# Four-head graph attention on one core: count tables added on GpSimd, two heads' shift rows added on TensorE

## The chip, the cores and the metric

The kernel runs on one core of a Trainium2 chip. The metric is the device time of one execution in microseconds (us), as the median of several runs. Engines are named as in the profile: PE is TensorE (PEld its weight loads), ACT is ScalarE, DVE is VectorE, POOL is GpSimd, SP is SyncE, which here only issues DMAs. "L2074" is line 2074 of the kernel before.

## The reference

The program is a long chain of graph and expert layers on 2500 nodes. The change touches one of them: the attention with four heads inside the third expert layer, whose result only decides which experts a node takes. With `h` the projected nodes and loops added to the 131072 edges:

```python
a_src = (h * att_src).sum(-1)
a_dst = (h * att_dst).sum(-1)
e = jax.nn.leaky_relu(a_src[src] + a_dst[dst], negative_slope=0.2)
e_max = jax.ops.segment_max(e, dst, num_segments=M)
ee = jnp.exp(e - e_max[dst])
denom = jax.ops.segment_sum(ee, dst, num_segments=M)
alpha = ee / (denom[dst] + 1e-16)
msg = h[src] * alpha[:, :, None]
agg = jax.ops.segment_sum(msg, dst, num_segments=M)
```

## The kernel before, in words

The edges are held as dense tables of counts, 2500 by 2500, in HBM: how often source s points to destination d. There are two such tables (`pairs2`), because GpSimd built them with two independent chains of scattered adds; the true count is their sum. The attention is then dense. For a tile of 125 sources (partitions) and a chunk of 500 destinations (columns) the four heads' scores are formed, put through exp, multiplied by the counts, and multiplied on PE with the source tile's values. There are 5 chunks (`NC`) of 20 tiles (`T`), so 100 tiles, numbered n, in the functions `l2j_sp`, `l2j_pe`, `l2j_act` and `l2j_dve` (L1902 to L2083). One stage, called the loop below.

The leaky relu is written as a maximum of two shifted lines, so that a score less its column's maximum is max(r1[d] + 0.8 a_src[s], r2[d]) and the remaining 0.2 a_src[s] is the bias of the exp. The rows r1 and r2 stand in `ROWS`, one row of 2500 per head, the same in all partitions. They are spread there from columns by matmuls (`spread_row`, L1584, four matmuls and an ACT copy per 500 columns). The rows of a chunk are made while the chunk before is worked on, one in every second tile (`row_at`, L1908).

Per tile n, before the change:

- SP loads 125 by 500 counts from each of the two tables into `J_IN[n % 3]` (four DMAs, L1921). The load into a buffer waits for `l2j_counted`, which PE gives once it has read the buffer's last contents (L1931).
- PE, `count` (L1936): an identity matmul for each of the two tables adds them in a PSUM bank. Each float32 matmul is two passes in the trace, so this is four entries of L1941.
- DVE, `score` (L2060): for heads 0 to 2 one instruction each, max(row r1 + column, row r2), both rows read from SBUF (L2068).
- Head 3 goes another way: ACT forms relu(row + column) (`rectify`, L2017, L2023), and PE adds the shift row r2 to it in PSUM (`fourth`, L1974): a bfloat16 matmul of ones with three bfloat16 parts of r2 (L1982), then an identity matmul of the relu (L1985).
- ACT takes exp of the four heads (L2047), heads 0 to 2 from SBUF and head 3 from PSUM.
- DVE, `prob` (L2071): one instruction over all four heads, min(exp, 1) times the counts, which it reads from PSUM, once for all heads (L2074).
- PE, `values` (L1945): four matmuls with 32 columns of weights each (eight passes of L1951).

The order on each engine is written out by hand. PE: for each n, `fourth(n+1)`, `count(n+1)`, then a transposition or a row when one is due, then `values(n)`. ACT: exp of heads 0 to 2, then `rectify(n+1)`, then exp of head 3, then a row's copy. DVE: `score(n+1)`, then `prob(n)`. Scores have three buffers (`J_E`), so `score(n)` waits for `values(n-3)`. Before the loop, eight rows are made for the first chunk (L1988), and SP has issued the loads of the first three tiles (L2628), which it does in the short stage before, between two barriers of all engines (`stage_end`, L171; `idle(sp)`, L2630). When chunk 1 begins, SP also issues a load of 2.4 MB for a later stage (`outs_ahead`, L1930). POOL's program ends with `pairs_pool` (L2647); it does nothing in the loop.

Of the kernel before, what the change touches and what calls it, by code (L numbers as in the profile page):

```python
# [51 lines left out]
          "gathered", "codes_ready", "l2j_rect", "l2j_fourth", "outs_loaded", "l3e_w", "l3e_rows", "l2h_blocks", "l2m_blocks", "l2j_at", "l3a_at", "params_loaded", "ahead_loaded", "edge_added", "sum_kept", "edge_coded")  # L52


def build(nc, a, out):
    ctx = ExitStack()
    with ctx:
# [1659 lines left out]
        def shifts_dve(dve, s, heads):  # L1717
# [15 lines left out]
            if heads == 4:  # L1733
                rest = C20[0][:]
                st.step(dve.tensor_copy(PARTS_4[:, :, 0], r2[:, :, 3]))
                st.step(dve.tensor_tensor(rest, r2[:, :, 3], PARTS_4[:, :, 0], ALU.subtract))
                st.step(dve.tensor_copy(PARTS_4[:, :, 1], rest))
                st.step(dve.tensor_tensor(rest, rest, PARTS_4[:, :, 1], ALU.subtract))
                st.go(dve.tensor_copy(PARTS_4[:, :, 2], rest))
# [162 lines left out]
        J_IN = [[flat(WORK, (2 * u + c) * CH, CH) for c in range(2)] for u in range(3)]  # L1902
        J_E = [flat(WORK, 6 * CH + u * 4 * CH, 4, CH)[0:P] for u in range(3)]
        J_OUT = flat(WORK, 18 * CH, CH)
        COUNT_BANKS, OUT_BANKS, BACK_BANK, ROW_BANK, FOURTH_BANKS = (0, 1), (2, 3), 4, 5, (6, 7)
# [15 lines left out]
        def l2j_load(sp, n):  # L1921
            c, t = n // T, n % T
            for table, to in zip(pairs2, J_IN[n % 3]):
                spread(sp, f"l2j_at{n % 3}", to, rows_of(table)[t:t + 1, :, c * CH:(c + 1) * CH]
                       .rearrange("t p n -> p (t n)"))

        def l2j_sp(sp):
            for n in range(3, NC * T):
                if n == T:
                    outs_ahead(sp)  # L1930
                sp.wait_ge(sem("l2j_counted"), n - 2)  # L1931
                l2j_load(sp, n)
            stage_end(sp)

        def l2j_pe(pe):
            def count(n):  # L1936
                pe.wait_ge(sem(f"l2j_at{n % 3}"), 2 * LOADED * (n // 3 + 1))
# [25 lines left out]
            def row(r):  # L1963
                if r >= 3:
                    pe.wait_ge(sem("l2j_row"), r - 2 if r < J_ROWS else r)
                if r % J_ROWS < J_ROWS - 1:
                    ins = spread_row(pe, shift_rows(4), row_of(r), row_bank(r))
                else:
                    for j in range(4):
                        ins = pe.matmul(PS[0:3, row_bank(r), j * P:(j + 1) * P], PARTS_4[:, 4 * (r // J_ROWS) + j, :],  # L1970
# [3 lines left out]
            def fourth(n):  # L1974
# [15 lines left out]
            count(0)  # L1990
            fourth(0)
            for n in range(NC * T):
                if n + 1 < NC * T:
                    fourth(n + 1)
                    count(n + 1)
# [8 lines left out]
        def l2j_act(act):  # L2004
# [12 lines left out]
            def rectify(n):  # L2017

                c, t = n // T, n % T
                if n >= 3:  # L2020
                    act.wait_ge(sem("l2j_used"), n - 2)
                act.wait_ge(sem("l2j_row"), J_ROWS * (c + 1))
                act.activation(J_E[n % 3][:, 3, :], ROWS[0:P, 3, c * CH:(c + 1) * CH], ACT.Relu,  # L2023
                               bias=GAT[2][:, t, 3:4]).then_inc(sem("l2j_rect"), 1)

            def row(r):
                act.wait_ge(sem("l2j_spread"), r + 1)
                if r % J_ROWS < J_ROWS - 1:
                    ins = keep_row(act, shift_rows(4), row_of(r), row_bank(r))
                else:  # L2030
                    c = r // J_ROWS
                    ins = act.activation(SHIFT_4[:, c * CH:(c + 1) * CH], PS[0:3, row_bank(r), 0:CH], ACT.Copy)
# [5 lines left out]
            for n in range(NC * T):  # L2038
                c, t = n // T, n % T
                for h in range(4):  # L2040
                    if h == 3 and n + 1 < NC * T:
                        rectify(n + 1)
                    if h == 3:
                        act.wait_ge(sem("l2j_fourth"), n + 1)
                    else:
                        act.wait_ge(sem("l2j_score"), 3 * n + h + 1)
                    act.activation(J_E[n % 3][:, h, :], J_E[n % 3][:, h, :] if h < 3 else PS[0:P, FOURTH_BANKS[n % 2], 0:CH],  # L2047
# [10 lines left out]

        def l2j_dve(dve):
            def score(n):  # L2060
# [6 lines left out]
                for h in range(3):  # L2067
# [3 lines left out]
            def prob(n):  # L2071
# [3 lines left out]
                                         PS[0:P, COUNT_BANKS[n % 2], 0:CH].unsqueeze(1).to_broadcast([P, 4, CH]),  # L2075
# [518 lines left out]
        def _(sp):  # L2594
# [33 lines left out]
            for n in range(3):  # L2628
# [150 lines left out]
```

## Time and profile before

| | us |
|---|---|
| median of 3 runs | 6096.5 |
| lowest and highest run | 6087.1 to 6108.18 |
| the profiled execution, its own time | 6115.51 |
| its span in the trace | 6113.7 |
| PE busy in the span | 5047.5 (83%) |
| DVE busy | 3758.0 (61%) |
| ACT busy | 1631.6 (27%) |
| POOL busy | 3028.9 (50%) |

The span is the time from the first to the last instruction of the execution that was profiled. That execution was 0.3% longer than the median of the runs. Shares of busy time are means over many stages with different limits. The loop of the change is the stretch from about 4150 to 4591 us, 7% of the span, in which POOL is idle.

### The profile page before, as it was taken

How to read it: one execution, taken by the hardware profiler on the slowest of the kernel's cores; microseconds unless marked ns; L12 is line 12 of the kernel's file. 1: busy time of each engine (PE TensorE's matmuls, PEld its weight loads, DVE VectorE, ACT ScalarE, POOL GpSimd, SP SyncE). 2: the span in 40 equal slices, each digit the busy share in tenths (PEclk: the TensorE clock that was granted, in tenths of full speed). 3: DMA queues.
4: the chain of work that ended last, by engine and by line, in shares of the span. 5: the costliest groups of instructions: out<-in, count | busy, mean ns of one | idle time of the engine just before them, and what ended most of it. 6: DMA issues, size and time to landing. Idle time of an engine off the chain costs nothing.

```text
span 6113.7 us, 70740 instructions
## 1 busy us (share of the span) xinstructions
PE 5047.5 (83%) x23777; PEld 2996.6 (49%) x23777; DVE 3758.0 (61%) x7236; ACT 1631.6 (27%) x2765; POOL 3028.9 (50%) x2051
## 2 busy tenths in 40 slices
PE   5766666655889898989667979788996999999999
PEld 3444444434445575557556756683333333222266
DVE  6798668876676602120234521598996998777744
ACT  2111111112122201220122211126772002666522
POOL 5777888888888887887877877000000000000000
PEclk8878777777899998998888879889998999999999
DMA  7767666665444596559799967894443110222200
GB/s 188 154 137 141 122 126 118 129 102 66 6 11 18 11 123 42 16 7 116 80 178 108 95 40 77 157 187 115 115 115 74 29 29 28 82 80 82 80 11 28
DMA packets 558595, 523.47 MB, mean 86 GB/s; under 512 B 263641, under 2 KB 489874, under 8 KB 557159
## 3 DMA queue, kind: packets, MB, share of 16 engines
q1 hardware_dynamic: 295560, 427.91, 31.5%
q0 software_dynamic: 261696, 90.13, 24.0%
q8 instruction: 166, 2.72, 0.2%
q14 instruction: 145, 1.19, 0.1%
q10 hardware_dynamic: 1028, 1.52, 0.1%
HBM read 365.58 MB, written 153.75 MB: 85 GB/s over the span
## 4 chain that ended last, share of the span: by engine, by line
PE 59%; DVE 12%; DMA 8%; SPq 7%; issue 7%; POOL 6%; ACT 1%; DVEq 0%; ACTq 0%; POOLq 0%; PEldq 0%
SPq L188 7%; PE PS L2427 6%; PE PS L1057 6%; PE PS L1448 5%; PE PS L2264 5%; PE PS L1029 5%; DVE MXS L2305 4%; DMA WORK<-x_table,WORK 3%; PE PS L1766 3%; PE PS L1040 3%; POOL sums L822 3%; PE PS L1941 3%; DVE XT L545 2%; DVE ROWS L545 2%; PE PS L1254 2%
## 5 line engine op out<-in xcount | busy, mean ns | idle before, releaser
L760 POOL DMA_INDIRECT pairs<-PAIR_CNT,PAIR_IDX x1364 | 2149.5, 1576 | 502.7 <-issue 461.7
L545 DVE SCALAR_TENSOR_TENSOR XT<-PS,ROWS 128x1024 f32<-128x1024 f32 (+1 forms) x704 | 694.2, 1050 | 164.6 <-PE PS L515 164.2
L822 POOL DMA_INDIRECT sums<-WORK,XT x340 | 531.0, 1562 | 176.4 <-issue 97.3
L2498 DVE SCALAR_TENSOR_TENSOR WORK<-WORK 125x1000 f32<-125x1000 f32 x400 | 462.3, 1198 | 152.3 <-ACT WORK L2466 151.6
L632 PE MATMUL PS<-WORK,IDENT 125*125 125x256 f32 x680 | 275.2, 494 | 273.6 <-DMA WORK<-x_table,WORK 273.2
L2264 PE MATMUL PS<-ROWS 32*125 32x500 f32 x3200 | 450.8, 633 | 29.0 <-DVE MXS L2305 19.4
L2305 DVE TENSOR_REDUCE MXS<-PS 125x4 f32<-125x2000 f32 x200 | 438.8, 2236 | 22.6 <-PE PS L2285 18.6
L515 PE MATMUL PS<-ROWS 128*128 128x512 bf16 x768 | 266.8, 472 | 215.4 <-DVE XT L545 157.7
L2466 ACT ACTIVATE WORK<-PS 125x1000 f32<-125x1000 f32 x400 | 380.0, 1002 | 239.1 <-PE PS L2415 239.1
L675 ACT ACTIVATE WORK<-PS 125x256 f32<-125x256 f32 x340 | 131.0, 385 | 1162.4 <-PE PS L632 1162.4
L1057 PE MATMUL PS<-WORK 128*125 128x256 f32 x1760 | 409.8, 388 | 3.7 <-ACT WORK L1126 3.7
L809 POOL DMA_INDIRECT WORK<-x_table,WORK x340 | 342.7, 1008 | 128.1 <-issue 87.2
L1705 DVE CUSTOM_DVE_ANT_0 ROWS<-ROWS 125x1250 f32<-125x1250 f32 x200 | 281.1, 1459 | 195.8 <-ACT ROWS L1691 195.3
L1029 PE MATMUL PS<-XT,WORK 128*128 128x500 f32 x880 | 394.0, 591 | 6.1 <-ACT WORK L1126 2.6
L1162 DVE SCALAR_TENSOR_TENSOR X<-PS,G,X 125x256 f32<-125x256 f32 x280 | 122.9, 480 | 443.8 <-PE PS L1057 443.4
L1057 PEld LDWEIGHTS PS<-WORK 128*125 128x125 f32 x1760 | 339.4, 193 | 91.1 <-issue 36.9
L1671 PE MATMUL PS<-IDENT,WORK 125*125 125x125 f32 x1920 | 260.3, 305 | 127.7 <-ACT ROWS L1691 70.2
L1448 PE MATMUL PS<-Y,WORK 125*125 x1600 | 355.0, 385 | 10.3 <-DMA WORK<-pairs 10.3
L1448 PEld LDWEIGHTS PS<-Y,WORK 125*125 125x125 f32 x1600 | 305.2, 191 | 64.6 <-issue 17.7
L632 PEld LDWEIGHTS PS<-WORK,IDENT 125*125 125x125 f32 x680 | 148.1, 237 | 362.3 <-DMA WORK<-x_table,WORK 339.5
L1671 PEld LDWEIGHTS PS<-IDENT,WORK 125*125 125x125 f32 x1920 | 254.4, 220 | 133.9 <-issue 87.8
L527 DVE SCALAR_TENSOR_TENSOR ROWS<-PS,WORK,XT 125x500 f32<-125x500 f32 x340 | 230.7, 736 | 139.8 <-PE PS L505 139.7
(352 smaller groups left out, 8032.4 us busy)
## 6 DMA issues: line engine op xcount, KB each, us to landing
WORK<-pairs SPq DMA_DIRECT2D x400, 218.8 KB
pairs<-ROWS SPq DMA_DIRECT2D x75, 976.6 KB, 7.2
WORK<-pairs SPq DMA_DIRECT2D x48, 1093.8 KB
WORK<-pairs SPq DMA_DIRECT2D x80, 546.9 KB
pairs<-PAIR_CNT,PAIR_IDX POOLq DMA_INDIRECT x1364
WORK<-pairs SPq DMA_DIRECT2D x40, 382.8 KB
XT<-pairs SPq DMA_DIRECT2D x12, 1093.8 KB
mask_t<-ROWS SPq DMA_DIRECT2D x40, 273.4 KB
```

The source lines that it names most:

```text
L188: sp.dma_start(dst[lanes], src[lanes], allow_slow_non_contiguous=True).then_inc(sem(name), 16)
L545: dve.scalar_tensor_tensor(junk[:, slot:slot + width // SUPER, :].rearrange("p a n -> p (a n)"), PS[:, bank + (0 if both else h):bank + (2 ...
L632: pe.matmul(PS[0:P, 2 + k % 2, 0:D], IDENT[0:P, 0:P], GATH[0:P, k % 8, :], start=False, stop=True).then_inc(sem("edge_added"), 1)
L760: pool.indirect_dma_start(table, bass.IndirectOffsetOnAxis(idx[:, n:n + 1], 0), cnt[:, n:n + 1], None, compute_op=ALU.add).then_inc(sem(do ...
L822: pool.indirect_dma_start(sums[c], bass.IndirectOffsetOnAxis(SROW[:, k:k + 1], 0), SUMMED[:, k % 8, :], None, compute_op=ALU.add).then_inc ...
L1029: ins = pe.matmul(PS[:, m, 0:CH], w1[:, k, m * 128:(m + 1) * 128], XT[:, k, c * CH:(c + 1) * CH], start=k == 0, stop=k == 1)
L1057: ins = pe.matmul(PS[0:P, 6 + j // 2, (j % 2) * D:(j % 2 + 1) * D], h, w3[:, k, :], start=k == 0, stop=k == kk - 1)
L1448: ins = pe.matmul(sums_of(j), TABLE_IN[u][0:P, j * P:(j + 1) * P], Y256[:, ds(i * TABLES + u, 1), :], start=False, stop=False, skip_group_ ...
L1671: ins = pe.matmul(PS[0:P, 3 * b + j // 4, j % 4 * P:(j % 4 + 1) * P], bufs[m % len(bufs)][c][0:P, j, b * P:(b + 1) * P], IDENT[0:P, 0:P], ...
L2264: ins = pe.matmul(PS[0:P, banks[g], 0:CH], HT[group(g), m, t * P:(t + 1) * P], HT[group(g), m, c * CH:(c + 1) * CH], start=True, stop=last)
L2305: dve.tensor_reduce(MXS[:, at:at + G4], PS[0:P, b:b + G4, 0:CH], AX, ALU.max).then_inc(sem("l3m_read"), 1)
L2498: dve.scalar_tensor_tensor(E3[q % 8], E3[q % 8], 1.0, A3[n % 4][0:P].unsqueeze(1).to_broadcast([P, 2, CH]), ALU.min, ALU.mult).then_inc(se ...
```

## The change

Three things move, and a few buffers with them.

1. The two tables of counts are added by POOL, in place in SBUF, in `J_IN[n][0]`; `prob` reads the counts there and no more from PSUM. `count` on PE is gone.
2. Head 2 goes the way of head 3: `rectify` forms two heads, `sums` on PE adds two shift rows (two matmuls of ones, two identity matmuls), exp reads two heads from PSUM. DVE's `score` forms two heads.
3. Of the eight rows of a chunk, six instead of seven are spread, and two instead of one are made as bfloat16 parts.

`J_IN` has four buffers instead of three, and the load into one waits for `l2j_prob` of the tile that used it. The PSUM banks of the counts now hold head 2.

```diff
-        J_IN = [[flat(WORK, (2 * u + c) * CH, CH) for c in range(2)] for u in range(3)]
-        J_OUT = flat(WORK, 18 * CH, CH)
-        COUNT_BANKS, OUT_BANKS, BACK_BANK, ROW_BANK, FOURTH_BANKS = (0, 1), (2, 3), 4, 5, (6, 7)
+        J_NB = 4
+        J_IN = [[flat(WORK, (2 * u + c) * CH, CH) for c in range(2)] for u in range(J_NB)]
+        J_OUT = ROWS[:, 7, 0:CH]
+        SUM_BANKS, OUT_BANKS, BACK_BANK, ROW_BANK = ((0, 1), (6, 7)), (2, 3), 4, 5
...
         def l2j_sp(sp):
-            for n in range(3, NC * T):
+            for n in range(J_NB, NC * T):
                 if n == T:
                     outs_ahead(sp)
-                sp.wait_ge(sem("l2j_counted"), n - 2)
+                sp.wait_ge(sem("l2j_prob"), n - J_NB + 1)
                 l2j_load(sp, n)
...
-            def count(n):
-                pe.wait_ge(sem(f"l2j_at{n % 3}"), 2 * LOADED * (n // 3 + 1))
-                if n >= 2:
-                    pe.wait_ge(sem("l2j_prob"), n - 1)
-                for q in range(2):
-                    ins = pe.matmul(PS[0:P, COUNT_BANKS[n % 2], 0:CH], IDENT[0:P, 0:P], J_IN[n % 3][q][0:P],
-                                    start=q == 0, stop=q == 1)
-                ins.then_inc(sem("l2j_counted"), 1)
...
-                if r % J_ROWS < J_ROWS - 1:
+                if r % J_ROWS < J_ROWS - 2:
...
-                pe.matmul(PS[0:P, FOURTH_BANKS[n % 2], 0:CH], ONES_3[:, 0:P], SHIFT_4[:, c * CH:(c + 1) * CH],
-                          start=True, stop=False)
-                pe.wait_ge(sem("l2j_rect"), n + 1)
-                pe.matmul(PS[0:P, FOURTH_BANKS[n % 2], 0:CH], IDENT[0:P, 0:P], J_E[n % 3][:, 3, :],
-                          start=False, stop=True).then_inc(sem("l2j_fourth"), 1)
+                for q in range(2):
+                    pe.matmul(PS[0:P, SUM_BANKS[n % 2][q], 0:CH], ONES_3[:, 0:P], SHIFTS[:, q, c * CH:(c + 1) * CH],
+                              start=True, stop=False)
+                for q in range(2):
+                    pe.wait_ge(sem("l2j_rect"), 2 * n + q + 1)
+                    pe.matmul(PS[0:P, SUM_BANKS[n % 2][q], 0:CH], IDENT[0:P, 0:P], J_E[n % 3][:, 2 + q, :],
+                              start=False, stop=True).then_inc(sem("l2j_summed"), 1)
...
-                act.activation(J_E[n % 3][:, 3, :], ROWS[0:P, 3, c * CH:(c + 1) * CH], ACT.Relu,
-                               bias=GAT[2][:, t, 3:4]).then_inc(sem("l2j_rect"), 1)
+                for h in (2, 3):
+                    act.activation(J_E[n % 3][:, h, :], ROWS[0:P, h, c * CH:(c + 1) * CH], ACT.Relu,
+                                   bias=GAT[2][:, t, h:h + 1]).then_inc(sem("l2j_rect"), 1)
...
-                    if h == 3 and n + 1 < NC * T:
+                    if h == 2 and n + 1 < NC * T:
                         rectify(n + 1)
...
+        def l2j_pool(pool):
+
+            for n in range(NC * T):
+                pool.wait_ge(sem(f"l2j_at{n % J_NB}"), 2 * LOADED * (n // J_NB + 1))
+                pool.tensor_tensor(J_IN[n % J_NB][0][0:P], J_IN[n % J_NB][0][0:P], J_IN[n % J_NB][1][0:P], ALU.add
+                                   ).then_inc(sem("l2j_counted"), 1)
...
-                for h in range(3):
+                for h in range(2):
...
-                                         PS[0:P, COUNT_BANKS[n % 2], 0:CH].unsqueeze(1).to_broadcast([P, 4, CH]),
+                                         J_IN[n % J_NB][0][0:P].unsqueeze(1).to_broadcast([P, 4, CH]),
...
-            for n in range(3):
+            for n in range(J_NB):
                 l2j_load(sp, n)
...
             pairs_pool(pool)
+            l2j_pool(pool)
```

In the stage before the loop, `shifts_dve` (L1717) makes the bfloat16 parts for two heads with the same five instructions, on 125 by 40 elements instead of 125 by 20, after a wait for one exp of ACT; that stage lasts from 4135.5 to 4140.5 us.

## Rows read from the trace of the kernel before

**Rows 1.** Busy us by stretch: length, PE, PEld, DVE, ACT, POOL; clock; DMA share, GB/s.
```profile
4340.00:4440.00 100.00, 100.00 (x419) 39.52 (x418) 94.89 (x92) 77.33 (x125) 0.00 (x0) 1.00 0.42 116
4529.00:4586.00 57.00, 57.00 (x213) 18.86 (x212) 57.00 (x57) 46.05 (x71) 0.00 (x0) 1.00 0.39 109
```
**Rows 2.** PE in order of time: start us, us, line, operation; a tile without and one with a row.
```profile
4281.01 0.42 PE L1982 MATMUL PS<-Y 3*125 3x500 bf16 x1
4281.36 1.10 PE L1985 MATMUL PS<-WORK,IDENT 125*125 125x500 f32 x2
4282.30 1.84 PE L1941 MATMUL PS<-WORK,IDENT 125*125 125x500 f32 x4
4284.07 1.05 PE L1951 MATMUL PS<-WORK,Y 125*32 125x500 f32 x8
4285.05 0.42 PE L1982 MATMUL PS<-Y 3*125 3x500 bf16 x1
...
4289.95 0.42 PE L1982 MATMUL PS<-Y 3*125 3x500 bf16 x1
```
**Rows 3.** DVE in order of time, in the stretch without rows.
```profile
4531.07 2.24 DVE L2074 SCALAR_TENSOR_TENSOR WORK<-WORK,PS 125x2000 f32<-125x2000 f32 x1
4533.22 2.04 DVE L2068 SCALAR_TENSOR_TENSOR WORK<-ROWS,GAT 125x500 f32<-125x500 f32 x3
4535.17 2.24 DVE L2074 SCALAR_TENSOR_TENSOR WORK<-WORK,PS 125x2000 f32<-125x2000 f32 x1
```
**Rows 4.** ACT in order of time at the loop's first tiles.
```profile
4154.41 0.66 ACT L2047 ACTIVATE WORK<-PS,GAT 125x500 f32<-125x500 f32 x1
4154.97 1.91 ACT L2047 ACTIVATE WORK<-WORK,GAT 125x500 f32<-125x500 f32 x3
4156.78 0.70 ACT L2023 ACTIVATE WORK<-ROWS,GAT 125x500 f32<-125x500 f32 x1
```
**Rows 5.** ACT in order of time, the copy of a spread row.
```profile
4287.11 0.58 ACT L1593 ACTIVATE ROWS<-PS 125x500 f32<-125x500 f32 x1
```
**Rows 6.** One line of DVE: L2498, two inputs in SBUF, 125 by 1000.
```profile
L2498 DVE SCALAR_TENSOR_TENSOR WORK<-WORK x400: 1191/1198/1202, 5161.3 to 5787.4; 125x1000 f32<-125x1000 f32 x134
```
**Rows 7.** POOL's memsets at the start of the program.
```profile
L798 POOL MEMSET ROWS<- x1: 2704/2704/2704, 0.8 to 0.8; 125x3125 f32 x1
L802 POOL MEMSET WORK<- x1: 924/924/924, 5.4 to 5.4; 1x1000 f32 x1
```
**Rows 8.** POOL and DVE in order of time in an earlier stage.
```profile
3136.04 1.46 DVE L1705 CUSTOM_DVE_ANT_0 ROWS<-ROWS 125x1250 f32<-125x1250 f32 x1 [6.48 <-ACT ROWS L1691]
...
3136.62 2.30 POOL L760 DMA_INDIRECT pairs<-PAIR_CNT,PAIR_IDX  x1 [0.31 <-issue]
```
**Rows 9.** POOL and DVE in order of time in another earlier stage.
```profile
3300.10 1.06 DVE L1812 SCALAR_TENSOR_TENSOR WORK<-WORK 125x875 f32<-125x875 f32 x1
...
3300.70 1.88 POOL L760 DMA_INDIRECT pairs<-PAIR_CNT,PAIR_IDX  x1 [0.30 <-issue]
```
**Rows 10.** Groups in 3600 to 3710 us, DVE with one input in PSUM.
```profile
L760 POOL DMA_INDIRECT pairs<-PAIR_CNT,PAIR_IDX x57 | 87.9, 1542 | 22.9 <-issue 16.8 <-DMA pairs<-PAIR_CNT,PAIR_IDX 6.1
L1289 DVE TENSOR_TENSOR ROWS<-PS,ROWS 125x512 f32<-125x512 f32 x16 | 11.1, 692 | 124.5 <-PE PS L1254 124.5
```
**Rows 11.** SP, PE and DVE in order of time around the loop's start.
```profile
4136.75 3.73 SPq L188 DMA_DIRECT2D WORK<-pairs  x9
...
4141.02 8.98 PE L1588 MATMUL PS<-IDENT,GAT 125*125 125x125 f32 x56 [17.14 <-SPq L178]
...
4155.10 2.24 DVE L2074 SCALAR_TENSOR_TENSOR WORK<-WORK,PS 125x2000 f32<-125x2000 f32 x1
```
**Rows 12.** DVE in order of time at the loop's end.
```profile
4587.45 2.24 DVE L2074 SCALAR_TENSOR_TENSOR WORK<-WORK,PS 125x2000 f32<-125x2000 f32 x1 [0.84 <-PE PS L1941]
```
**Rows 13.** SP and PE in order of time around the early load.
```profile
4225.80 3.89 SPq L188 DMA_DIRECT2D XT<-outs_e  x2
...
4243.37 3.70 PE L1941 MATMUL PS<-WORK,IDENT 125*125 125x500 f32 x4 [4.75 <-DMA WORK<-pairs]
```

More of the change, by code:

```diff
@@ L1725, in shifts_dve @@
                 st.wait()
-                st.go(dve.tensor_scalar(r1[:, :, 3:4], dst[:, :, 3:4], 0.8, None, ALU.mult))
+                st.go(dve.tensor_scalar(r1[:, :, 2:4], dst[:, :, 2:4], 0.8, None, ALU.mult))
             st.go(dve.scalar_tensor_tensor(r2, dst, 0.2, mx, ALU.mult, ALU.subtract))
@@ L1733, in shifts_dve @@
             if heads == 4:
[L1734 to L1739, printed above, removed]
+                rest = GAT[7][:, :, 0:2]
+                dve.wait_ge(sem(s + "_own_out"), 1)
+                st.step(dve.tensor_copy(PARTS[:, :, :, 0], r2[:, :, 2:4]))
+                st.step(dve.tensor_tensor(rest, r2[:, :, 2:4], PARTS[:, :, :, 0], ALU.subtract))
+                st.step(dve.tensor_copy(PARTS[:, :, :, 1], rest))
+                st.step(dve.tensor_tensor(rest, rest, PARTS[:, :, :, 1], ALU.subtract))
+                st.go(dve.tensor_copy(PARTS[:, :, :, 2], rest))
             scaled_dve(dve, st, heads)
@@ L1897, in l2f_norm_act @@
             stage_end(act)
-        J_IN = [[flat(WORK, (2 * u + c) * CH, CH) for c in range(2)] for u in range(3)]
-        J_E = [flat(WORK, 6 * CH + u * 4 * CH, 4, CH)[0:P] for u in range(3)]
-        J_OUT = flat(WORK, 18 * CH, CH)
-        COUNT_BANKS, OUT_BANKS, BACK_BANK, ROW_BANK, FOURTH_BANKS = (0, 1), (2, 3), 4, 5, (6, 7)
+        J_NB = 4
+        J_IN = [[flat(WORK, (2 * u + c) * CH, CH) for c in range(2)] for u in range(J_NB)]
+        J_E = [flat(WORK, (2 * J_NB + u * 4) * CH, 4, CH)[0:P] for u in range(3)]
+        J_OUT = ROWS[:, 7, 0:CH]
+        SUM_BANKS, OUT_BANKS, BACK_BANK, ROW_BANK = ((0, 1), (6, 7)), (2, 3), 4, 5
         J_ROWS, ROW_LAG = 8, 3
@@ L1922, in l2j_load @@
             c, t = n // T, n % T
-            for table, to in zip(pairs2, J_IN[n % 3]):
-                spread(sp, f"l2j_at{n % 3}", to, rows_of(table)[t:t + 1, :, c * CH:(c + 1) * CH]
+            for table, to in zip(pairs2, J_IN[n % J_NB]):
+                spread(sp, f"l2j_at{n % J_NB}", to, rows_of(table)[t:t + 1, :, c * CH:(c + 1) * CH]
                        .rearrange("t p n -> p (t n)"))
         def l2j_sp(sp):
-            for n in range(3, NC * T):
+            for n in range(J_NB, NC * T):
                 if n == T:
                     outs_ahead(sp)
-                sp.wait_ge(sem("l2j_counted"), n - 2)
+                sp.wait_ge(sem("l2j_prob"), n - J_NB + 1)
                 l2j_load(sp, n)
@@ L1969, in row, with sums @@
                     for j in range(4):
-                        ins = pe.matmul(PS[0:3, row_bank(r), j * P:(j + 1) * P], PARTS_4[:, 4 * (r // J_ROWS) + j, :],
+                        ins = pe.matmul(PS[0:3, row_bank(r), j * P:(j + 1) * P],
+                                        PARTS[:, 4 * (r // J_ROWS) + j, r % J_ROWS - J_ROWS + 2, :],
                                         IDENT_Y[:, 0:P], start=True, stop=True)
                 ins.then_inc(sem("l2j_spread"), 1)
-            def fourth(n):
+            def sums(n):
                 c = n // T
@@ L1981, in fourth @@
                     pe.wait_ge(sem("l2j_row"), J_ROWS * (c + 1))
[L1982 to L1986 removed]
+                for q in range(2):
[5 more added lines that the diff above has]
+                              start=False, stop=True).then_inc(sem("l2j_summed"), 1)
             for r in range(J_ROWS):
                 row(r)
[L1990 to L1991 removed]
+            sums(0)
             for n in range(NC * T):
                 if n + 1 < NC * T:
[L1994 to L1995 removed]
+                    sums(n + 1)
                 if n >= T and n % T == 3:
@@ L2031, in row @@
                     c = r // J_ROWS
-                    ins = act.activation(SHIFT_4[:, c * CH:(c + 1) * CH], PS[0:3, row_bank(r), 0:CH], ACT.Copy)
+                    ins = act.activation(SHIFTS[:, r % J_ROWS - J_ROWS + 2, c * CH:(c + 1) * CH],
+                                         PS[0:3, row_bank(r), 0:CH], ACT.Copy)
                 ins.then_inc(sem("l2j_row"), 1)
```

20 lines of the change are left out of this document (10 added, 10 removed).

## The prediction

> **What bounds the kernel now.** I first read busy time by stretch. Between 4340 and 4440 us PE is busy for all of the 100 us, at a granted clock of 1.00, while DVE has 95, ACT 77 and POOL nothing; in the last chunk, where no rows are spread, PE and DVE are both busy throughout [rows 1]. So two engines are at their limit, and the order of time gives the two limits. On PE [rows 2] a tile without a row takes 4285.05 - 4281.01 = 4.04 us: ones 0.35, the fourth head's sum 0.94, the four passes of the counts 1.77, values 0.98. The next tile, which makes a row, takes 4289.95 - 4285.05 = 4.90, so a row costs 0.86. On DVE [rows 3] a tile takes 4535.17 - 4531.07 = 4.10: 2.15 from the start of `prob` to the next score and 1.95 for three scores, 0.65 each. PE sets the pace where rows alternate, (4.04 + 4.90) / 2 = 4.47, and DVE where there are none. The first `prob` starts at 4155.10 [rows 11] and the last, 99 tiles later, at 4587.45 [rows 12]: 432.35 us, 4.37 per tile. That number the change has to beat.
>
> **PE.** `count` goes (-1.77); one matmul of ones (0.35) and one sum (0.94) come: 4.04 - 1.77 + 1.29 = 3.56 per tile, 4.42 with a spread row. 24 tiles have one then (28 before); the eight rows of parts are four short bfloat16 matmuls each and cost little.
>
> **ACT.** One relu comes, and one exp moves from SBUF to PSUM. Steps from start to start [rows 4]: an exp from PSUM 0.56, three exps from SBUF 1.81, so 0.60 each; a relu reads SBUF as they do, and I take 0.60. Six instructions: 2 x 0.60 + 2 x 0.60 + 2 x 0.56 = 3.52, and at most 0.58 more, 4.10, with a row's copy [rows 5]. ACT was covered by PE; it now stands beside PE.
>
> **DVE's own work.** One score goes (-0.65). `prob` reads the counts from SBUF instead of PSUM. The nearest rows are `prob` itself, 2.24 us for 2000 elements with one input in PSUM [rows 3], and L2498, the same operation with both inputs in SBUF, 1.198 for 1000 [rows 6]. The difference, 1.04 for 1000 elements, leaves 0.16 fixed in either, so the source changes nothing. DVE: 2.15 + 2 x 0.65 = 3.45.
>
> If that were all, three engines would stand at about 3.5, and the loop would gain some 0.5 us per tile. It is not all.
>
> **The add on POOL, and what it shares with DVE.** The trace of before has no two-input POOL instruction, so I bound it. Two memsets give POOL's rate for one stream: (2704 - 924) / (3125 - 1000) = 0.84 ns per element and 0.09 us fixed [rows 7]. An add moves three streams, two in and one out. All at once, 500 elements take 0.42 + 0.09 = 0.51 us; two steps take 0.92, three one after the other 1.34. I take 1.13, the middle of the upper two, because two reads at once is the least likely, and keep 0.51 and 1.34 as ends.
>
> Alone on its engine that would be hidden: POOL is idle in the loop and works up to four tiles ahead. But other stages show POOL waiting for DVE. POOL's scattered add reads its indices from SBUF. Between 3600 and 3710 us, where DVE's instructions have one input in PSUM, 57 of them have a mean of 1.54 us [rows 10]. At 3136.62 one takes 2.30, 0.76 more, up to 3137.38; DVE was then in an instruction with two SBUF inputs (a row and a mask) that ended at 3137.50 [rows 8]. At 3300.70 one takes 1.88, 0.34 more, up to 3301.04; DVE's instruction with two SBUF inputs ended at 3301.16 [rows 9]. Both times POOL was let go 0.12 before DVE's recorded end. So a POOL instruction that reads SBUF waits until a DVE instruction with two SBUF inputs is done. In the loop after the change every DVE instruction is of that kind: the scores were, and `prob` becomes one, because its counts move from PSUM to SBUF.
>
> What these rows don't show is the other direction, DVE waiting for POOL, since POOL's reads there are one index per partition. A reader that is locked out while DVE reads needs DVE's gaps; DVE at 3.45 of a 4 us tile leaves too few, the counts come late, and DVE waits for them. Or POOL gets the path between two instructions and DVE's next one stands. Either way the times add: 3.45 + 1.13 = 4.58 us per tile, more than the 4.37 of before, and more than PE and ACT need even with a row, so rows are hidden. Bounds: 3.45 + 0.51 = 3.96 and 3.45 + 1.34 = 4.79, and 0.07 more per tile where POOL breaks the overlap of two DVE instructions, 4.86.
>
> The Trainium skill, "SBUF — State Buffer", section "Who interferes with whom", says the same in both directions: a VectorE instruction with two SBUF inputs contends with a GpSimd instruction that reads SBUF, whichever comes second is blocked for the whole instruction. The trace agrees for one direction, POOL behind DVE [rows 8, 9]. By that rule the sum is the one above; without it, the loop would run at the pace of ACT and PE. The skill's "GPSIMD Engine Reference", section 3.1, gives 4497 ns for an add of 2048 float32 elements; scaled to 500 that is an estimate of 1.10 us, with which a tile would take 4.55 and the loop 3 us less than by my 1.13. No run here shows that figure yet.
>
> **Start, loads and the early load.** Four more DMA issues stand before the barrier: nine take 3.73 us, 0.41 each, and PE starts 0.5 us after the last [rows 11], so the barrier moves by +1.6. One spread row becomes a row of parts, about -0.5. The first `prob` needs eight ACT instructions instead of waiting for six scores, about 0.9 later. Sum: first `prob` +2.0. DVE's instructions in the stage before grow from 20 to 40 elements; SP's issues reach to 0.5 us before PE's start there [rows 11] and cover that, so 0. Loads are released by `prob` instead of `count`, with one more buffer: four tiles ahead instead of three, and nobody waits. The early load stays a bottleneck: SP issues it at 4225.80, right behind the load of tile 19, and PE waited 4.75 us for tile 20 until 4243.37 [rows 13]. That is 19.2 us after the release of tile 19's load, four issues of 0.41 or 1.6 us before 4225.80. After the change it runs from `prob(15)` to `prob(20)`, five tiles less `prob`, 5 x 4.58 - 2.2 = 20.7, against 17.6 + 1.6 + 1.1 for the add: no stall at 4.58, about 4 us at 3.8.
>
> **Sum.** 2.0 + 99 x 4.58 - 432.35 = +23 us. The tail behind the last `prob` is unchanged. All of this is against the profiled execution (6115.5, span 6113.7), which was 19 above the median; I add it to the median, 6096.5 + 23, about 6120. A measurement of this kernel can tell about 0.3%, 18 us, from no change.
>
> **Rivals.**
> *POOL's add costs DVE nothing* (it only waits, or slips into moments in which DVE doesn't read). Then 48 tiles around spread rows run at PE's (3.56 + 4.42) / 2 = 3.99, 16 around rows of parts at ACT's (3.52 + 4.10) / 2 = 3.81, 36 at PE's 3.56, together 381, less one tile 377; with about 4 for the early load that is 2 + 377 + 4 - 432 = -49, so 6048. It decides if DVE is held less than about 0.35 us per tile, the distance from 3.45 to the 3.8 of this mean. For it: DVE's instruction there, beside POOL's, is no longer than its 875 elements ask, 1.06 us [rows 9]. Against it: the add needs at least 0.51 if it only uses DVE's gaps.
> *The add holds DVE only briefly.* If only reads count and two go in 0.7 to 1.07, a tile takes 4.15 to 4.52, which is 19 below to 17 above before: no change that can be told. For it: the two-step price of 0.92 lies in the middle, at 2 + 99 x 4.37 - 432 = +2.
> *PE loses its clock.* At 1.13 of POOL per tile PE is idle for a fifth of the time. After its 4.75 us wait [rows 13] four passes took 3.70 instead of 1.84 [rows 2], the lower of the two levels, 1.2 instead of 2.4 GHz. If gaps of a microsecond did that in every tile, PE would need 2 x 3.56 = 7.1 us, more than DVE's 4.58, and the loop 2 + 99 x 7.1 - 432 = +273, 6370. Against it: the gaps are a quarter of that wait.
> *The change does not relieve PE.* Excluded: what goes (1.77) is more than what comes (1.29).
>
> **Chances and numbers.** Serialised with 1.07 us or more: 0.54, predicted 6120, up to 6096.5 + 2 + 99 x 4.86 - 432 = 6147. Brief hold: 0.26, 6078 to 6114. No hold, or one of 0.5 to 0.7: 0.18, 6048 to 6078. Clock: 0.02. The range from 6075 to 6150 takes in the first two, and leaves 0.20 out. Faster 0.18, same 0.26, slower 0.56.
>
> **What would show it.** Right: L2074 and L2068 stand start to start at about 4.58 per tile, with DVE busy or held all the time; POOL's adds start only near the end of a DVE instruction, or DVE's instructions behind them are late or long; PE has about 1 us of idle time per tile, put down to DVE. PE's tile adds up to 3.56 and ACT's to 3.52. Wrong: PE or ACT without gaps and a tile under 4.1; POOL's add well under 0.7 us; or a granted clock below 1.00 in the loop.

## The result, and the profile after

Both kernels were run twelve times. The kernel after took 6118.3 us (median, 6108.0 to 6126.7), the kernel before 6088.9 us (6082.7 to 6108.2). The means, 6118.0 and 6092.5, have a ratio of 1.0042, 95% interval 1.0031 to 1.0053. The kernel after is slower by 0.42%, or 25.6 us, inside the range and on the side that had the largest chance.

The profiled execution after took 6114.6 us, almost the same as the one of before, 6115.5. That equality misleads: the stages ahead of the loop happened to run 24 us shorter in the execution after. So I compare the loop itself, as the prediction did, from the first `prob` to the last [rows 11, 12]. First the one-line view of `prob` after: count, durations in ns (least, median, most), first and last start.

```profile
L2077 DVE SCALAR_TENSOR_TENSOR WORK<-WORK x100: 2226/2229/3275, 4132.1 to 4584.5; 125x2000 f32<-125x2000 f32 x100
```

From 4132.08 to 4584.50 is 452.42 us, 4.57 per tile, against 432.35 and 4.37 before: +20.1. The first `prob` comes 20.81 us after the stage's first instruction on DVE, against 19.57 before: +1.2. Together +21.3.

Busy time by stretch after (columns as in [rows 1]):

```profile
4250.00:4350.00 100.00, 84.43 (x368) 29.75 (x368) 94.64 (x65) 85.27 (x141) 37.20 (x22) 0.98 0.37 106
```

PE, busy all the time before [rows 1], is down to 84 of 100 us, ACT is at 85, and DVE at 95 is the engine with the least room. But busy time of DVE now holds time in which it stands. DVE and POOL in order of time, in the stretch in which rows alternate:

```profile
4346.80 2.24 DVE L2077 SCALAR_TENSOR_TENSOR WORK<-WORK 125x2000 f32<-125x2000 f32 x1 [0.63 <-ACT WORK L2043]
4348.96 2.37 DVE L2071 SCALAR_TENSOR_TENSOR WORK<-ROWS,GAT 125x500 f32<-125x500 f32 x2
4351.25 2.23 DVE L2077 SCALAR_TENSOR_TENSOR WORK<-WORK 125x2000 f32<-125x2000 f32 x1
4353.40 2.37 DVE L2071 SCALAR_TENSOR_TENSOR WORK<-ROWS,GAT 125x500 f32<-125x500 f32 x2
4356.12 2.24 DVE L2077 SCALAR_TENSOR_TENSOR WORK<-WORK 125x2000 f32<-125x2000 f32 x1 [0.35 <-ACT WORK L2043]
4358.28 2.37 DVE L2071 SCALAR_TENSOR_TENSOR WORK<-ROWS,GAT 125x500 f32<-125x500 f32 x2
4360.57 2.23 DVE L2077 SCALAR_TENSOR_TENSOR WORK<-WORK 125x2000 f32<-125x2000 f32 x1
...
4347.76 2.38 POOL L2059 TENSOR_TENSOR WORK<-WORK 125x500 f32<-125x500 f32 x1 [2.12 <-DMA WORK<-pairs]
4353.18 1.41 POOL L2059 TENSOR_TENSOR WORK<-WORK 125x500 f32<-125x500 f32 x1 [3.04 <-DMA WORK<-pairs]
```

Each pair of scores takes 2.37. The same pair takes 1.38 where no add meets it, in this stretch of the same loop in which POOL had no load to work on; and there a tile, start to start, is 4216.45 - 4213.00 = 3.45:

```profile
4213.00 2.23 DVE L2077 SCALAR_TENSOR_TENSOR WORK<-WORK 125x2000 f32<-125x2000 f32 x1
4215.15 1.38 DVE L2071 SCALAR_TENSOR_TENSOR WORK<-ROWS,GAT 125x500 f32<-125x500 f32 x2
4216.45 2.23 DVE L2077 SCALAR_TENSOR_TENSOR WORK<-WORK 125x2000 f32<-125x2000 f32 x1
```

Nothing in the list of waits names this 1.00 us, which I call the hold; it sits inside the duration of the score. POOL shows the other half of it. The add that starts at 4347.76 falls into `prob` (4346.80, 2.24) and lasts until 4350.14, 1.10 after `prob` ends at 4349.04. Alone, ahead of the loop, the add takes 1.24:

```profile
4117.45 1.24 POOL L2059 TENSOR_TENSOR WORK<-WORK 125x500 f32<-125x500 f32 x1 [0.51 <-DMA WORK<-pairs]
```

So the add at 4347.76 did not move while `prob` ran, was let go 0.14 before `prob`'s recorded end, and the score that started at 4348.96 then stood until the add was done. Whichever of the two comes second stands.

Without rows, at the loop's end, tiles are 4.45 apart:

```profile
4564.63 2.23 DVE L2077 SCALAR_TENSOR_TENSOR WORK<-WORK 125x2000 f32<-125x2000 f32 x1
4566.79 2.37 DVE L2071 SCALAR_TENSOR_TENSOR WORK<-ROWS,GAT 125x500 f32<-125x500 f32 x2
4569.08 2.23 DVE L2077 SCALAR_TENSOR_TENSOR WORK<-WORK 125x2000 f32<-125x2000 f32 x1
```

With rows they alternate, 4356.12 - 4351.25 = 4.87 and 4360.57 - 4356.12 = 4.45. That is a second loss. PE in order of time shows where it is made, and the list of waits (line, what it waited for: us, times, longest; 4150 to 4620 us) how often:

```profile
4347.52 1.94 PE L1981 MATMUL PS<-WORK,IDENT 125*125 125x500 f32 x4
4350.83 1.14 PE L1588 MATMUL PS<-IDENT,GAT 125*125 125x125 f32 x8 [1.37 <-ACT ROWS L1593]
4351.89 1.05 PE L1944 MATMUL PS<-WORK,Y 125*32 125x500 f32 x8
```

```profile
PE PS L1944 <- DVE WORK L2077: 35.7, 36, 3.0
ACT WORK L2043 <- DVE WORK L2071: 29.4, 45, 1.8
PE PS L1588 <- ACT ROWS L1593: 27.6, 19, 2.4
```

In its tile n PE issues the sums of tile n + 1, then the spread of a row, then the values of tile n. The spread waits until ACT has copied the row before out of the one bank. That row was spread at tile n - 2, and with ROW_LAG 3 its copy stands in ACT's program behind the four exps of tile n + 1, two of which need the sums that PE has just made. So PE, ACT and PE again form a ring, in which each step waits for the one before; `values(n)` stands behind it, and with it the buffers of the tiles that follow. The prediction did not see this.

### The profile page after: what moved, and what is told of

It is laid out like the page before. It is cut to its first block, busy times and chain, and to the rows that moved or that the text cites. A ratio compares the mean times of both kernels' runs of the same rounds, so it can differ in the third digit from the quotient of the medians.

```text
span 6112.8 us, 70439 instructions
## 1 busy us (share of the span) xinstructions
PE 4977.2 (81%) x23593; PEld 2952.1 (48%) x23657; DVE 3782.2 (62%) x7136; ACT 1681.9 (28%) x2865; POOL 3204.8 (52%) x2151
## 3 DMA queue, kind: packets, MB, share of 16 engines
q14 instruction: 131, 1.07, 0.1%
## 4 chain that ended last, share of the span: by engine, by line
PE 54%; DVE 19%; issue 8%; DMA 7%; POOL 5%; SPq 5%; ACT 2%; DVEq 0%; ACTq 0%; POOLq 0%; PEldq 0%
PE PS L2430 6%; PE PS L1057 6%; PE PS L1448 6%; PE PS L2267 5%; PE PS L1029 5%; DVE MXS L2308 4%; SPq L188 4%; DVE XT L545 3%; DVE ROWS L1705 3%; PE PS L1767 3%; PE PS L1040 3%; DVE ROWS L545 2%; DMA WORK<-x_table,WORK 2%; PE PS L1254 2%; POOL sums L822 2%
## 5 line engine op out<-in xcount | busy, mean ns | idle before, releaser
L2059 POOL TENSOR_TENSOR WORK<-WORK 125x500 f32<-125x500 f32 x100 | 166.4, 1666 | 581.2 <-DMA WORK<-pairs 581.2
L515 PE MATMUL PS<-ROWS 128*128 128x512 bf16 x704 | 253.8, 482 | 233.1 <-DVE XT L545 169.8
L1448 PEld LDWEIGHTS PS<-Y,WORK 125*125 125x125 f32 x1600 | 306.1, 192 | 65.2 <-issue 17.8
```

Source lines behind the costliest of these rows:

```text
L1448: ins = pe.matmul(sums_of(j), TABLE_IN[u][0:P, j * P:(j + 1) * P], Y256[:, ds(i * TABLES + u, 1), :], start=False, stop=False, skip_group_ ...
```

## Experiments

Two theories were to be told apart. The forecast's: what costs time is the add on POOL, because it and DVE's instructions with two SBUF inputs take turns, so their times add. The rival: the add is harmless and the loop is held by what stands beside it, PE, ACT and the rows between them. "Loop" is first `prob` to last, read from one profiled execution of each kernel; "(one)" marks a single run. Twelve runs of the kernel before lie between 6082.7 and 6108.2, so a few us between single runs say nothing, and there the loop decides.

| kernel | loop, us | per tile | time, us | kernel before beside it |
|---|---|---|---|---|
| before | 432.4 | 4.37 | 6088.9 | |
| after | 452.4 | 4.57 | 6118.3 | 6088.9 |
| no add | 414.6 | 4.19 | 6077.8 (one) | 6086.6 (one) |
| half the add | 428.2 | 4.33 | 6096.0 (one) | 6086.6 (one) |
| memset in its place | 414.7 | 4.19 | 6078.3 (one) | 6091.8 |
| counts on POOL alone | 502.8 | 5.08 | 6172.9 (one) | 6086.6 (one) |
| before + idle add | 431.2 | 4.36 | 6096.8 (one) | 6093.5 |
| after, row two ahead | 439.3 | 4.44 | 6107.8 | 6093.5 |
| no add, row two ahead | 372.9 | 3.77 | 6030.5 (one) | 6091.8 |
| before, row two ahead | 431.4 | 4.36 | 6099.9 | 6090.2 |
| split prob | 416.7 | 4.21 | 6081.2 | 6093.5 |
| split, row two ahead | 377.6 | 3.81 | 6049.2 | 6091.8 |
| the same, add not held back | 422.3 | 4.27 | 6095.0 | 6090.2 |
| before, counts in bfloat16 | 403.8 | 4.08 | 6066.0 | 6093.5 |

Loop and time don't agree to the microsecond. In the kernel after and the four built on it that were run several times, the mean time stands 4 to 12 us worse against before than the loop does (with the row two ahead +17.7 against +6.9); in the two built on before, it is -1 to +3. Start and tail account for some 3 us of it in the kernel after (see the sum in the next section); the rest is open.

**No add.** The add is left out, and `prob` waits for the loads and takes the first table alone.

```diff
-                dve.wait_ge(sem("l2j_counted"), n + 1)
+                dve.wait_ge(sem(f"l2j_at{n % J_NB}"), 2 * LOADED * (n // J_NB + 1))
...
-            l2j_pool(pool)
```

> The changed kernel without POOL's add: prob takes the first table alone, so the second table's counts are left out; everything else, the loads too, is as in the changed kernel. Theory (the add holds DVE for about 1.0 us per tile): DVE falls to 3.45 us per tile, the loop to the pace of ACT and PE, 377 to 400 us from the first to the last prob against 452 in the changed kernel and 432 before; the whole about 6035 to 6060. Rival (the add is hidden and the loop is slow because ACT, PE or the loads are): 440 to 452, no gain.

All pairs are 1.38 again and the loop is 37.8 us shorter than after and 17.8 shorter than before: the add is what made the change slower. The time, 6077.8, is 8.8 below before, one run each, less of a gain than I expected. And the loop is 414.6, 4.19 per tile, not the 377 to 400 of my theory, though DVE has 3.45 of work. The waits (4150 to 4540 us) say why:

```profile
DVE WORK L2077 <- ACT WORK L2043: 52.5, 38, 3.0
PE PS L1588 <- ACT ROWS L1593: 26.3, 19, 1.6
```

The ring through the row's copy remains, and two tiles take 9.33 us (PE's spreads at 4348.43 and 4357.76). Both theories hold a part.

**Half the add.** POOL adds 250 of the 500 columns; the other half of the second table is left out.

```diff
-                pool.tensor_tensor(J_IN[n % J_NB][0][0:P], J_IN[n % J_NB][0][0:P], J_IN[n % J_NB][1][0:P], ALU.add
-                                   ).then_inc(sem("l2j_counted"), 1)
+                pool.tensor_tensor(J_IN[n % J_NB][0][0:P, 0:CH // 2], J_IN[n % J_NB][0][0:P, 0:CH // 2],
+                                   J_IN[n % J_NB][1][0:P, 0:CH // 2], ALU.add).then_inc(sem("l2j_counted"), 1)
```

> POOL adds only the first 250 of the 500 columns; the other half of the second table's counts is left out. Theory (DVE stands while POOL's instruction reads, so the price goes with its length): DVE's pair of scores is lengthened by about 0.5 us instead of 1.0, about 3.95 per tile, loop 395 to 415. Rival (a fixed price for each POOL instruction): still about 1.0 per tile, loop 445 to 452.

The shortest add is 0.70, and a pair takes 1.84 (DVE and POOL in order of time; this add waited for `prob` first):

```profile
4342.81 1.84 DVE L2071 SCALAR_TENSOR_TENSOR WORK<-ROWS,GAT 125x500 f32<-125x500 f32 x2
...
4341.17 2.29 POOL L2059 TENSOR_TENSOR WORK<-WORK 125x250 f32<-125x250 f32 x1 [3.21 <-DMA WORK<-pairs]
```

So 0.70 of add holds DVE for 1.84 - 1.38 = 0.46, and 1.24 holds it for 1.00: in both cases the add's own time less 0.24. The hold goes with the length of the add; it is not a fixed price. The loop, 428.2, misses the 395 to 415 that I expected, since the ring stands here too (PE waits 27.5 us for the row's copy between 4150 and 4540).

**Counts alone.** The first part of the change without the second: POOL adds the counts, DVE scores three heads as before.

```diff
...
-                for h in range(2):
+                for h in range(3):
                     dve.scalar_tensor_tensor(J_E[n % 3][:, h, :], ROWS[0:P, h, cols], GAT[2][:, t, h:h + 1],
...
```

> The first part of the change alone: POOL adds the counts and prob reads them from SBUF, but three heads are scored on DVE and one goes over PE, as before the change. Theory: DVE 4.10 + 1.0 = 5.1 us per tile, loop about 500, the whole about 6160 (70 above before). Rival (the add costs DVE nothing, the second part of the change is what costs): DVE 4.10 per tile, PE 2.3, loop 406 to 410, about 25 below before.

Three scores take 3.01 instead of 2.03, again 0.98 more, and a tile 5.08 = 4.10 + 0.98. The loop is 70 us longer than before; moving the third head to ACT and PE then gives 50 back (502.8 to 452.4). So the change is one loss and one gain, and the loss is the add. This kernel also showed a lower clock (last section).

**An idle add beside the kernel before.** POOL adds two stretches of an unused row under each `prob`, whose counts are in PSUM.

```diff
...
+            for n in range(NC * T):
...
+                pool.wait_ge(sem("l2j_score"), 3 * n + 3)
+                pool.tensor_tensor(ROWS[0:P, 7, 1000:1000 + CH], ROWS[0:P, 7, 0:CH], ROWS[0:P, 7, CH:2 * CH], ALU.add
...
```

> The kernel before, and beside it an add of 125 by 500 on POOL in a part of SBUF that nothing else uses, one per tile, started when the tile's last score is done, so that it lies under prob, which here has one input in SBUF and one in PSUM. Nothing is left out. Theory (POOL holds only DVE instructions with two SBUF inputs): add about 1.24 us, prob 2.15, nothing is lengthened; loop 430 to 437, the whole as before. Rival (POOL's add holds any DVE instruction): about 1.0 more per tile, 5.1, loop about 505 and the whole about 70 above before.

DVE and POOL in order of time:

```profile
4347.21 2.23 DVE L2082 SCALAR_TENSOR_TENSOR WORK<-WORK,PS 125x2000 f32<-125x2000 f32 x1
...
4347.44 1.26 POOL L2064 TENSOR_TENSOR ROWS<-ROWS 125x500 f32<-125x500 f32 x1 [3.65 <-DVE WORK L2076]
```

The add runs inside `prob` in 1.26, `prob` keeps its 2.23, and the loop is 431.2 against 432.4. The same add is free under an instruction that has one input in PSUM. The cost belongs to the pairing.

**A memset in the add's place.** It writes 500 unused columns and reads nothing, and each waits for the memset before it; the second table is left out.

```diff
-                pool.tensor_tensor(J_IN[n % J_NB][0][0:P], J_IN[n % J_NB][0][0:P], J_IN[n % J_NB][1][0:P], ALU.add
-                                   ).then_inc(sem("l2j_counted"), 1)
+                if n:
+                    pool.wait_ge(sem("l2j_counted"), n)
+                pool.memset(ROWS[0:P, 7, 1000:1000 + CH], 0.0).then_inc(sem("l2j_counted"), 1)
```

> The changed kernel with a GpSimd memset of 125x500 elements on unused columns in place of the add, at the same place and with the same waits (prob takes the first count table alone; the second table's counts are left out). The half-width add held VectorE's scores 0.46 us a tile (pair 1.84 instead of 1.38) and the whole one 1.00 (2.38), each 0.24 below the add's own time alone. Theory A: what holds VectorE is GpSimd's use of SBUF, whatever the operation, so a memset of time m holds a score pair by m less 0.24 us; between 0.5 and 1.3 us of m the pair shows 1.64 to 2.4 us, and the loop from the first prob to the last lies between 418 and 452 us. Theory B: only GpSimd instructions with two inputs from SBUF hold VectorE; then the pair stays at 1.38 us and the loop at 414 to 416 us, as without the add.

The memset falls into scores and `prob` alike (DVE and POOL in order of time):

```profile
4342.00 1.39 DVE L2072 SCALAR_TENSOR_TENSOR WORK<-ROWS,GAT 125x500 f32<-125x500 f32 x2 [0.43 <-PE PS L1944]
...
4342.00 0.52 POOL L2061 MEMSET ROWS<- 125x500 f32 x1 [5.10 <-DMA WORK<-pairs]
```

It takes 0.52, the pair stays at 1.38 to 1.39, the loop is 414.7, as theory B said. It is not any use of SBUF by POOL that holds DVE. Whether reading alone does it, or two inputs, was not tried.

**The row two tiles ahead.** One number of the kernel after, against the ring.

```diff
-        J_ROWS, ROW_LAG = 8, 3
+        J_ROWS, ROW_LAG = 8, 2
```

> The changed kernel with ACT copying a row two tiles after PE made it, instead of three. Theory for what is left over the 4.45 us of DVE and POOL (4.57 measured): in tiles with a row PE waits for ACT's copy of the row before, which stands behind the next tile's exps, so values and the scores after it come late; with the earlier copy that wait goes and the loop takes 440 to 446 instead of 452, the whole 6 to 12 below the changed kernel. Rival (the rest is ACT's work in those tiles itself): 450 to 455, no gain.

Every wait of PE for the row's copy is gone, and the loop is 439.3 us, 4.44 per tile: 3.45 and the hold of 0.99. So the ring was worth 13.1 us. The ratio to before is 1.0029 (1.0018 to 1.0040).

**No add, row two ahead.** Both edits, the second table left out as above.

```diff
-            l2j_pool(pool)
...
-        J_ROWS, ROW_LAG = 8, 3
+        J_ROWS, ROW_LAG = 8, 2
```

> The changed kernel without the GpSimd add (prob takes the first count table alone; the second table's counts are left out) and with the row two tiles ahead. Without the add and at three tiles the loop from the first prob to the last took 414.6 us, 4.19 a tile, where VectorE's own work is 3.45 and PE's mean 3.94. Theory: the 0.25 above PE's work was the wait of PE for the row copy, so here the loop takes 388 to 398 us (PE's 3.94 a tile), about 20 less, and the time is about 6055 (6045 to 6068, one run). Rival: the two scored heads are held by something else, the loop stays at 410 us or more, the time at 6070 or more.

The loop is 372.9 us. The theory holds, its number was too high: I had counted a spread row in every second tile, but only 24 of the 100 tiles have one. With the ring gone, the add costs 439.3 - 372.9 = 66.4 us of the loop; with the ring it costs only 37.8, because the two losses cover each other.

**The kernel before, row two ahead.** The same one number, as a control.

```diff
-        J_ROWS, ROW_LAG = 8, 3
+        J_ROWS, ROW_LAG = 8, 2
```

> The kernel before with the shift row two tiles ahead instead of three, nothing else. In the changed kernel this took 13 us off the loop, because PE waited there for ScalarE's copy of the last row (27.6 us in 19 waits between 4150 and 4620 us). The trace of before shows no such wait: PE is busy throughout where rows alternate. Theory: the ring through ScalarE came with the change (two more ScalarE instructions stand ahead of the copy), so here the loop stays at 429 to 435 us and the time within 0.3% of before. Rival: the shorter lead is a gain in either kernel; then the loop is 10 us or more shorter and the time 6075 to 6083.

Loop 431.4, ratio 1.0004 (0.9990 to 1.0017; its runs scatter from 6081.8 to 6110.3). The ring came with the change. By the order of PE's instructions, the four passes of `count` stood between the sums and the spread [rows 2] and covered the copy. The last experiment below bears this out.

**The split.** `prob` becomes two instructions. The exps of heads 2 and 3 stay in PSUM, so its second half has one input there, and POOL's add is held back until the first half of an earlier `prob` is done.

```diff
...
-                dve.scalar_tensor_tensor(J_E[n % 3], J_E[n % 3], 1.0,
+                for h, e in ((0, J_E[n % 3][:, 0:2, :]), (2, PS[0:P, b:b + 2, 0:CH])):
+                    dve.scalar_tensor_tensor(J_E[n % 3][:, h:h + 2, :], e, 1.0,
...
+                if n >= J_NB:
+                    pool.wait_ge(sem("l2j_prob"), 2 * (n - 2) + 1)
```

> The changed kernel with prob in two instructions: heads 0 and 1 from SBUF, heads 2 and 3 from PSUM, where ACT leaves their exp; POOL's add of tile n waits until the first of them is done in tile n-2, so that it lies under the second, which has one SBUF input (the counts). Nothing is left out. Theory: DVE 3.45 + 0.13 for one more instruction = 3.6; the add, 1.24 long, lies under the 1.2 of the second instruction but for about 0.2; loop 380 to 405, the whole 6040 to 6065, below both kernels. Rival (POOL's add holds any DVE instruction): about 4.6 per tile, loop 450 to 460.

The hold falls from 1.00 to 0.16 (pairs of 1.54). The time misses what I expected, though: 6081.2, ratio 0.9981 (0.9969 to 0.9992). The loop, 416.7, is that of the kernel without the add, again held by the ring.

**The split, row two ahead.** The split kernel with the same number.

```diff
-        J_ROWS, ROW_LAG = 8, 3
+        J_ROWS, ROW_LAG = 8, 2
```

> The kernel with prob in two instructions (the one in which the GpSimd add runs under the half that reads PSUM), and each shift row spread two tiles ahead of its scores' use instead of three. With three, its trace alternates: PE waits 1.37 us in every second tile for ScalarE's copy of the row before, and two tiles take 9.32 us, though PE has only 7.88 us of work in them (3.41 each and 1.07 for the row) and VectorE 7.4. Theory: that ring PE, ScalarE, PE was the bound there; without it two tiles take 7.9 to 8.1 us, the loop from the first prob to the last takes 391 to 402 us instead of 416.7, and the time is 6055 to 6070 us, some 15 to 25 below the split kernel's 6081 and 24 to 38 below the kernel before. Rival: the alternation comes from the order of exps and relus on ScalarE whatever the lag, and the loop stays above 410 us, the time within 8 us of 6081.

6049.2 us, ratio 0.9928 (0.9915 to 0.9942): faster than both kernels, and faster than I expected, by the same error about the rows. The loop is 377.6. POOL's adds take their 1.25 under the half that reads PSUM (DVE and POOL in order of time), and PE, DVE and ACT are all near their limit (busy time by stretch, columns as in [rows 1]):

```profile
4343.44 1.54 DVE L2073 SCALAR_TENSOR_TENSOR WORK<-ROWS,GAT 125x500 f32<-125x500 f32 x2
4345.05 1.20 DVE L2081 SCALAR_TENSOR_TENSOR WORK<-WORK 125x1000 f32<-125x1000 f32 x1
4346.17 1.19 DVE L2081 SCALAR_TENSOR_TENSOR WORK<-PS,WORK 125x1000 f32<-125x1000 f32 x1
...
4346.39 1.24 POOL L2061 TENSOR_TENSOR WORK<-WORK 125x500 f32<-125x500 f32 x1 [2.60 <-DVE WORK L2081]
```

```profile
4250.00:4350.00 100.00, 97.57 (x441) 34.60 (x438) 98.12 (x106) 99.53 (x172) 32.45 (x26) 1.00 0.48 134
```

**The same, with the add not held back.** Only POOL's wait is taken out; the loads still order the data.

```diff
-                if n >= J_NB:
-                    pool.wait_ge(sem("l2j_prob"), 2 * (n - 2) + 1)
```

> The kernel with the split prob and the row two tiles ahead, but with the GpSimd add free to start as soon as its loads have landed, not held back to the half of prob that reads PSUM. With the hold-back its loop from the first prob to the last took 377.6 us, a score pair 1.55. Theory: what counts is which VectorE instruction the add meets. Free, it meets the scores or the SBUF half in most tiles and holds them up to 1.00 us there, so pairs (or SBUF halves) of 1.9 to 2.4 us appear, the loop takes 390 to 440 us and the time is 6060 to 6110. Rival: splitting prob is enough, since half of VectorE's time in prob leaves the path free; then no instruction is longer than with the hold-back, the loop is within 3 us of 377.6 and the time within 8 us of 6049.

DVE in order of time:

```profile
4343.15 1.19 DVE L2079 SCALAR_TENSOR_TENSOR WORK<-WORK 125x1000 f32<-125x1000 f32 x1
4344.26 1.19 DVE L2079 SCALAR_TENSOR_TENSOR WORK<-PS,WORK 125x1000 f32<-125x1000 f32 x1
4345.37 2.37 DVE L2071 SCALAR_TENSOR_TENSOR WORK<-ROWS,GAT 125x500 f32<-125x500 f32 x2
```

Pairs of 1.88 to 2.38 are back, the loop is 422.3, the ratio 1.0003 (0.9993 to 1.0013). One wait on POOL is worth 44.7 us: what counts is which DVE instruction the add meets.

**Counts in bfloat16.** The kernel before, with the count matmuls reading the upper halves of the float32 tables, every second bfloat16 element; small whole numbers keep their value in them.

```diff
-                    ins = pe.matmul(PS[0:P, COUNT_BANKS[n % 2], 0:CH], IDENT[0:P, 0:P], J_IN[n % 3][q][0:P],
+                    ins = pe.matmul(PS[0:P, COUNT_BANKS[n % 2], 0:CH], IDENT_Y[:, 0:P],
+                                    J_IN[n % 3][q][0:P].bitcast(BF16).rearrange("p (n o) -> p n o", o=2)[:, :, 1],
                                     start=q == 0, stop=q == 1)
```

> The kernel before, with PE adding the counts from the upper halves of the float32 numbers as bfloat16 (small whole numbers are exact there), so each count matmul is one pass instead of two. Nothing is left out. Theory (before, PE and DVE stand at 4.04 and 4.10, with PE at 4.90 in a tile with a row): PE 3.2, and 4.06 with a row, so DVE's 4.10 bounds all tiles; loop 406 to 412, the whole about 22 below before. Rival (a matmul that reads every second 16-bit number takes twice as long): loop 432, no gain.

The four passes, 1.84 together, become two of 0.60 together, and the loop runs at DVE's pace, 4343.56 to 4347.65, 4.09 per tile. Ratio 0.9952 (0.9938 to 0.9966). It relieves PE of most of the same work as the change without giving it to POOL. And it shows what `count` covered. ACT's program is that of before, only `count` is shorter by 1.24, and PE, which in the kernel before has no wait for the row's copy in this list, now waits once per spread row (4150 to 4540 us):

```profile
PE PS L1588 <- ACT ROWS L1593: 32.7, 24, 1.5
```

DVE sets the pace here, so the wait costs the loop nothing; part of it may be PE running ahead of DVE.

## Why the prediction was right, step by step

**The add, and that the times add.** Right in kind, off in size. Alone the add takes 1.24; I had 1.13 between 0.51 and 1.34. The estimate from the Trainium skill, "GPSIMD Engine Reference", section 3.1, was 1.10. What the add costs DVE is less than its length, 1.00. The 0.14 by which it was let go ahead of `prob`'s recorded end is part of the 0.24 between them; the rest is not shown. The rule of the Trainium skill, "SBUF — State Buffer", section "Who interferes with whom", that I weighed against the trace holds in both directions: POOL stood behind `prob` (2.38 instead of 1.24), the score stood behind POOL (pairs of 2.37 instead of 1.38), and neither stood where `prob` had an input in PSUM. The memset, 0.52 with no hold, agrees with it as well, since the rule speaks of a GpSimd instruction that reads.

**"Rows are hidden"** was wrong. The step compared 4.58 with what PE and ACT need with a row, and so compared sums of work; the ring is a chain across two engines, and its length is no engine's busy time. With it `prob` came 0.35 later in a tile with a row, and the loop 13.1 us. So the forecast of 4.58 per tile was met (4.57) by two errors that cancel: 3.45 + 1.00 + 0.12 instead of 3.45 + 1.13. With a hold of 1.00 alone the case would have been my second rival, the brief hold of 0.7 to 1.07: the kernel with the row two ahead is that case, +6.9 us in the loop and a ratio of 1.0029. The case with the largest chance, serialised with 1.07 or more, was met in its number, while the hold stayed below its bound.

**The rival in which the add costs nothing** was priced at -49. Its work sums were close, its time was not. Without the add the loop gains 17.8, since the ring holds it; only with the ring gone does it gain 59.5 (372.9), somewhat more than my sum of 377 for the 99 tiles and 4 for the early load.

**DVE's own work:** 3.45, as forecast; the source of the counts makes no difference to `prob` by itself (2.23 from SBUF, 2.24 from PSUM). **PE:** 3.41 per tile instead of 3.56, because the two matmuls of ones take 0.56 together, not 2 x 0.35; a spread row costs 1.06 (4350.83 to 4351.89) instead of 0.86. **ACT:** 3.53 a tile where it sets the pace (in the kernel with the memset, `prob` at 4502.84 and 4506.37), against 3.52.

**Start:** +1.2 for the first `prob` against +2.0; PE's start moved by 7.1 - 5.5 = +1.6, as forecast, and the rest did not come. **The early load:** I expected no stall. POOL waited 11.76 us for it, until 4220.20, and `prob` 1.57 for POOL; the four adds that had piled up then ran one after the other in 9.48, with holds in `prob` (3.27) as well as in the scores (3.38). The term that failed is 5 x 4.58: while POOL had no load to work on, no add met DVE, three of the five tiles took about 3.5, and DVE asked for tile 20 some 3 us sooner (`prob(15)` at 4200.61, `prob(19)` at 4216.45). **PE's clock:** 0.95 to 1.00 in the four stretches of 100 us from 4150 on. A granted clock below 1.00 was one of my signs of being wrong, and it came, but without a loss of the size of that rival.

**Sum:** +1.2 and +20.1 are +21.3, forecast +23. The tail was not unchanged: from the last `prob` to the end it took 6112.8 - 4584.50 = 1528.3 against 6113.7 - 4587.45 = 1526.2 before, +2.1, which I have not traced further. Together that is +23.4; the means differ by 25.6, interval 19 to 32, and the medians by 29.3. That the median came within 2 us of 6120 is partly luck: I had added 23 to the 6096.5 of three runs, and twelve runs put the kernel before at 6088.9.

## What to carry to other kernels

An operation that is moved to an idle engine is not free if it shares a path with the engine that is short of time: before moving it, look for the pairs of instructions that would take turns, and place the moved one, with a wait if need be, under an instruction that leaves the path free. The hold does not appear among the waits; it shows as one form of instruction with two durations. And taking work off a busy engine also takes away cover: look at what stood behind that work in its queue and what it will wait for then.

## What the runs showed that I had not expected

- A POOL memset of 125 by 500 takes 0.52 and does not hold DVE at all (pairs 1.38), though it comes at the same place as an add that holds it for 1.00.
- With the counts alone on POOL, PE's granted clock fell and stayed down through the loop. Busy time by stretch, and two executions of the values' matmuls in order of time:

```profile
4340.00:4440.00 100.00, 83.92 (x283) 26.89 (x276) 97.95 (x80) 67.00 (x108) 41.66 (x20) 0.65 0.36 100
```

```profile
4339.76 1.90 PE L1944 MATMUL PS<-WORK,Y 125*32 125x500 f32 x8 [0.64 <-DVE WORK L2077]
...
4349.94 1.05 PE L1944 MATMUL PS<-WORK,Y 125*32 125x500 f32 x8 [0.87 <-DVE WORK L2077]
```

  The same eight matmuls take 1.90 or 1.05, at the levels of 1.2 and 2.4 GHz; the mean granted clock is 0.65, where the kernel after has 0.98. PE had stood for DVE before both. DVE set the pace there (5.08 = 4.10 + 0.98), so the loop shows no cost of it.
- A bfloat16 view of float32 data with a stride of two elements is no slower on PE: a count matmul takes 0.30 in one pass, against 0.46 for each of two float32 passes.
